# A selective scan on eight cores: four exchanged states, another order on ScalarE, and a first scan after two units

## The chip, the cores and the metric

The kernel runs on the 8 cores of one Trainium2 chip. Each core works on its own two images and exchanges nothing with the others. The metric is the device time of the slowest core in microseconds (us).

## What is computed

A block of a vision network with a state-space scan, on 16 images of 128 channels and 64 x 64 tokens. Cut to what matters here:

```python
h = conv1x1(x, fc1); h = silu(depthwise3x3(h))       # 256 channels
xi, z = split(conv1x1(h, in_proj)); xi = silu(xi)
for k in (forward, backward):                        # over the 4096 tokens
    dt, B, C = split(x_proj[k] @ xi)                 # 16 + 16 + 16 rows
    dt = softplus(dt_proj[k] @ dt + b)
    hs[n] = hs[n] * exp(dt * A[n]) + (dt * xi) * B[n]    # n = 0..15, token after token
    y += sum_n(hs[n] * C[n]) + D * xi
y = conv1x1(layernorm(y) * silu(z), out_proj)
out = conv1x1(layernorm(y), fc2) + x
```

## The kernel before

**Tiles.** The 256 inner channels are two halves of 128 partitions. The tokens of an image are eight windows of 512. A *step* is one window in one direction; a core has 2 images x 2 directions x 8 windows = 32 steps, numbered s = 0 to 31 (`walk`). Steps 0 to 7 are image 0 forward, 8 to 15 image 0 backward, and so on. A *unit* (q) is half a window, 256 tokens, for which TensorE makes convolution, xi and z; there are 32 units, and `plan_units` gives each step an early and a late one (steps 0 to 5), one late one (6 to 20) or none. `AHEAD = 5` units are made before the first step.

**A state in a step.** For each n of 16 states ScalarE makes `decay` = exp(dt A) (`decays`, L931), VectorE makes `u` = (dt x) B in PSUM (L1203) and runs the scan (L1210), once per half, GpSimd multiplies the result h by C (`hc`, L1335), and TensorE adds hc to y, turned, in `y_bank` (L514), three states later. `dtx_bank` holds dt x in PSUM, filled by ScalarE at the end of the step before (L905). decay, h and hc are rings of four states: a scan waits for the hc four states back, hc waits for y four states back.

**Exchanged states.** For the states in `SWAPPED` = (4, 7, 10) the places of u and decay are exchanged: GpSimd makes u for both halves in the decay ring (L1316, after hc of n - 3), and ScalarE writes the decays to the u bank in PSUM (`swapped_decays`, L951) once the scan before has freed it. VectorE then has only the scans. 

**The next step's dt** is made beside a step: low ranks (TensorE, L546), their copy and B, C to DRAM and back (ScalarE's queue, L883 to L899), dt projection (L556), Abs and Relu (L913, L914), Exp and Ln (L920, L922), sum and product with x (GpSimd, L1304, L1312).

**After a backward step** a window's y is normalized, gated with z, projected, normalized and projected again (`post1`, `post2`; steps 9 to 17 and 25 to 31). Statistics are VectorE's (L1180 to L1194), the inverse root and the shift GpSimd's (L1284 to L1289), normalizing ScalarE's (L992).

**Order.** Every engine's program is written out by hand; each engine works strictly in that order and waits on semaphores. xi and z of each unit go to DRAM by SP's queue, and xi comes back a window at a time with three weight tensors (`load_window`).

Of the kernel before, what the change touches and what calls it, by code (L numbers as in the profile page):

```python
# [31 lines left out]
P = 128  # L32
# [56 lines left out]
SWAPPED = (4, 7, 10)  # L89
# [94 lines left out]
def build(nc, d):  # L184

    ctx = ExitStack()
    with ctx:
# [39 lines left out]
        minus_one = sb("minus_one", [P, BLOCKS])  # L227
# [33 lines left out]
        var_eps = [sb(f"var_eps{i}", [P, BLOCKS]) for i in range(2)]  # L261
        rstd = [sb(f"rstd{i}", [P, BLOCKS]) for i in range(2)]
# [19 lines left out]


# [100 lines left out]
        def _(sp):  # L384
# [23 lines left out]
            def store_pre(q, b, hw):  # L408
# [5 lines left out]
                sp.dma_start(xi_to, xi_out[:, :, :]).then_inc(s_xi_st, 16)  # L414
                wait(sp, s_za, q + 1)
                sp.dma_start(z_to, z_out[:, :, :]).then_inc(s_z_st, 16)

            def load_window(s1, b, k, win, par, skips=0):
# [47 lines left out]
            pre_in(1)  # L466
            for q in range(AHEAD):
# [3 lines left out]
                if q == 1:  # L471
                    load_window(0, 0, 0, 0, 0)

            def step(st):
# [3 lines left out]
                if not st.last:  # L478
# [30 lines left out]
        def _(pe):  # L509
# [22 lines left out]
            def in_proj(bank, base, a, done):  # L532
# [3 lines left out]
                for c in range(HALVES):  # L536
                    last = mm(out, in_w[:, c, cols], hidden[:, c, :], start=(c == 0), stop=(c == HALVES - 1))
# [127 lines left out]
            conv_alone(1, 1)  # L665
# [4 lines left out]
            for q in range(AHEAD - 3):  # L670
                xi_alone(q, q % 2)
                z_alone(q, q % 2)
                conv_alone(q + 2, q % 2)

            pe.wait_ge(s_setup_act, 2)
            pe.wait_ge(s_setup_dve, SETUP_DVE)
            low_ranks(0, 0)
            q = AHEAD - 3
            xi_alone(q, q % 2)
            z_alone(q, q % 2)  # L680
            q = AHEAD - 1
            conv_alone(q, q % 2, 0, 8)
            dt_proj(0, 0)
            conv_alone(q, q % 2, 8)
            q = AHEAD - 2
            xi_alone(q, q % 2)
            dt_proj(0, 1)
            z_alone(q, q % 2)
            q = AHEAD - 1
            xi_alone(q, q % 2)  # L690
            z_alone(q, q % 2)
            pe.wait_ge(s_xia, AHEAD)
            pe.wait_ge(s_za, AHEAD)

            def project(st, n):
# [4 lines left out]
                if n == 1:  # L700
# [732 lines left out]
```

## Time and profile before

| what | value |
|---|---|
| median of 3 runs (lowest to highest) | 1965.13 us (1963.56 to 1981.42) |
| the profiled execution | 1969.61 us, span 1967.8 us |
| busy VectorE (DVE) | 1764.2 us (90%) |
| busy GpSimd (POOL) | 1657.6 us (84%) |
| busy TensorE (PE) | 1470.5 us (75%) |
| busy ScalarE (ACT) | 1269.3 us (65%) |

Times are of the slowest core's execution. An engine that is idle is waiting for a semaphore; the trace names the engine and line whose event came last, or "issue" where it finds none. Busy times of matmuls include pipelining, so a busy PE is not one at its peak. In names the buffer numbers are left out.

### The profile page before, as it was taken

How to read it: one execution, taken by the hardware profiler on the slowest of the kernel's cores; microseconds unless marked ns; L12 is line 12 of the kernel's file. 1: busy time of each engine (PE TensorE's matmuls, PEld its weight loads, DVE VectorE, ACT ScalarE, POOL GpSimd, SP SyncE). 2: the span in 40 equal slices, each digit the busy share in tenths (PEclk: the TensorE clock that was granted, in tenths of full speed). 3: DMA queues.
4: the chain of work that ended last, by engine and by line, in shares of the span. 5: the costliest groups of instructions: out<-in, count | busy, mean ns of one | idle time of the engine just before them, and what ended most of it. 6: DMA issues, size and time to landing. Idle time of an engine off the chain costs nothing.

```text
span 1967.8 us, 22693 instructions; the slowest of 8 cores (1952.4 to 1967.8 us)
## 1 busy us (share of the span) xinstructions
PE 1470.5 (75%) x7012; PEld 1113.8 (57%) x7012; DVE 1764.2 (90%) x2192; ACT 1269.3 (65%) x2117; POOL 1657.6 (84%) x868
## 2 busy tenths in 40 slices
PE   6889888897777778878798877765566666766665
PEld 5566666675555556655577655554344444544553
DVE  1089999889999999999999999999999999999991
ACT  1377777776667777677677666665555666656652
POOL 0188898888989998988999888999998989998982
PEclk9877787787888888888777777786766677877776
DMA  3455556555554545455565565544445445544430
GB/s 84 137 168 177 162 188 206 180 177 191 184 189 174 174 170 183 166 189 173 174 199 174 172 208 178 178 170 174 178 168 182 175 152 179 184 164 168 171 129 32
DMA packets 116957, 333.56 MB, mean 170 GB/s; under 512 B 48134, under 2 KB 65872, under 8 KB 84068
## 3 DMA queue, kind: packets, MB, share of 16 engines
q10 hardware_dynamic: 38912, 270.55, 39.0%
q1 hardware_dynamic: 77924, 61.56, 11.6%
q8 instruction: 55, 0.90, 0.2%
q14 instruction: 66, 0.54, 0.1%
HBM read 309.01 MB, written 23.07 MB: 169 GB/s over the span
## 4 chain that ended last, share of the span: by engine, by line
DVE 25%; PE 21%; issue 20%; POOL 18%; ACT 10%; DMA 4%; ACTq 1%; SPq 1%; DVEq 0%; POOLq 0%
DVE h L1210 18%; POOL hc L1335 14%; DVE u_bank L1203 7%; PE y_bank L514 4%; PE post_bank L524 3%; PE pre_bank L556 2%; PE u_bank L524 2%; PE post_bank L609 2%; PE pre_bank L546 2%; DMA dt_b<-in_dt_b 2%; POOL decay L1316 2%; ACT decay L931 1%; ACT u_bank L951 1%; ACT o L992 1%; POOL dt L1304 1%
## 5 line engine op out<-in xcount | busy, mean ns | idle before, releaser
L1335 POOL TENSOR_TENSOR hc<-h,bc_rows 128x1024 f32<-128x1024 f32 x512 | 1203.8, 2361 | 155.4 <-DVE h L1210 147.2
L1210 DVE TENSOR_TENSOR_SCAN h<-decay,carry,u_bank 128x512 f32<-128x512 f32 x728 | 888.6, 1262 | 6.8 <-ACT carry L945 6.6
L514 PE MATMUL y_bank<-ident,hc 128*128 128x128 f32 x4096 | 662.4, 319 | 195.5 <-POOL hc L1335 175.6
L514 PEld LDWEIGHTS y_bank<-ident,hc 128*128 128x128 f32 x4096 | 571.8, 165 | 359.7 <-POOL hc L1335 243.8
L931 ACT ACTIVATE decay<-dt,A 128x512 f32<-128x512 f32 x832 | 550.4, 713 | 70.3 <-DVE h L1210 67.4
L1203 DVE TENSOR_TENSOR u_bank<-dtx_bank,bc_rows 128x512 f32<-128x512 f32 x832 | 529.4, 682 | 58.9 <-ACT dtx_bank L905 57.9
L951 ACT ACTIVATE u_bank<-dt,A 128x512 f32<-128x512 f32 x192 | 130.3, 686 | 225.8 <-DVE h L1210 225.7
L1210 DVE TENSOR_TENSOR_SCAN h<-u_bank,carry,decay 128x512 f32<-128x512 f32 x168 | 205.0, 1261 | 50.0 <-issue 44.0
L1316 POOL TENSOR_TENSOR decay<-dtx,bc_rows 128x1024 f32<-128x1024 f32 x96 | 226.7, 2362 | 22.7 <-DMA bc_rows<-bc_scratch 22.7
L556 PE MATMUL pre_bank<-low_rows,dt_w 16*128 16x512 f32 x128 | 97.5, 851 | 99.0 <-ACT dt_lin L914 98.3
L546 PE MATMUL pre_bank<-xi,low_w 128*48 128x512 f32 x128 | 101.4, 939 | 90.4 <-ACT xi_out L858 50.1
L1304 POOL TENSOR_TENSOR dt<-dt_exp,dt_lin 128x512 f32<-128x512 f32 x64 | 81.6, 1276 | 90.1 <-ACT dt_exp L922 90.1
L524 PE MATMUL pre_bank<-x_halo,conv_w 128*128 128x256 f32 x540 | 145.3, 414 | 0.8 <-DMA x_halo<-in_x 0.8
L524 PE MATMUL post_bank<-x_halo,conv_w 128*128 128x256 f32 x432 | 122.6, 439 | 4.2 <-ACT xi_out L858 4.2
L1210 DVE TENSOR_TENSOR_SCAN h<-decay,u_bank 128x512 f32<-128x512 f32 x104 | 120.7, 1203 | 2.5 <-ACT carry L945 2.0
L524 PEld LDWEIGHTS pre_bank<-x_halo,conv_w 128*128 128x128 f32 x540 | 107.5, 210 | 15.4 <-DMA x_halo<-in_x 1.2
L524 PEld LDWEIGHTS post_bank<-x_halo,conv_w 128*128 128x128 f32 x432 | 92.2, 223 | 21.0 <-issue 7.3
L546 PEld LDWEIGHTS pre_bank<-xi,low_w 128*48 128x48 f32 x128 | 18.5, 170 | 135.5 <-issue 70.3
L556 PEld LDWEIGHTS pre_bank<-low_rows,dt_w 16*128 16x128 f32 x128 | 23.9, 232 | 116.0 <-ACT dt_lin L914 106.4
L1312 POOL TENSOR_TENSOR dtx<-dt,xi 128x512 f32<-128x512 f32 x64 | 81.9, 1281 | 0.0
L609 PE MATMUL post_bank<-out_w,gated 128*128 128x256 f32 x232 | 74.0, 454 | 4.4 <-ACT o L977 4.4
L514 PE MATMUL post_bank<-ident,o 128*128 128x128 f32 x116 | 29.0, 400 | 63.7 <-ACT o L992 63.7
(122 smaller groups left out, 1538.5 us busy)
## 6 DMA issues: line engine op xcount, KB each, us to landing
bc_rows<-bc_scratch ACTq DMA_DIRECT2D x256, 1024.0 KB, 5.2
xi<-xi_scratch SPq DMA_DIRECT2D x32, 512.0 KB, 5.6
xi_scratch<-xi_out SPq DMA_DIRECT2D x32, 256.0 KB, 3.3
z_scratch<-z_out SPq DMA_DIRECT2D x32, 256.0 KB, 4.3
z_in<-z_scratch SPq DMA_DIRECT2D x16, 512.0 KB, 5.1
x_in<-in_x SPq DMA_DIRECT2D x16, 256.0 KB, 5.7
out<-result SPq DMA_DIRECT2D x16, 256.0 KB, 2.7
x_halo<-in_x SPq DMA_DIRECT2D x28, 128.0 KB, 7.8
```

The costliest lines, as they stand in the source:

```text
L514: return mm(out, in_, ident[:, :], is_transpose=True, start=start, stop=True, skip_group_check=True)
L524: last = mm(out, conv_w[:, tap, a * P:(a + 1) * P], x_halo[par][:, dy:dy + ROWS, dx:dx + W], start=(tap == 0), stop=False)
L546: last = mm(pre_bank[0:LOW, :], low_w[:, c, :], xi[par][:, c, :], start=(c == 0), stop=(c == HALVES - 1))
L556: mm(pre_bank[:, :], dt_w[:, a * P:(a + 1) * P], low_rows[0:RANK, :], start=True, stop=True).then_inc(s_dtp, 1)
L609: mm(out, gated[:, c, j * P:(j + 1) * P], out_w[:, c, :], start=(c == 0), stop=False)
L931: last = run(decay[:, n % RING, a, :], dt[s % 2][:, a, :], ACT.Exp, scale=A[:, s // WINS % DIRS, a, n:n + 1])
L951: run(u_bank[a][:, :], dt[s % 2][:, a, :], ACT.Exp, scale=A[:, s // WINS % DIRS, a, n:n + 1]).then_inc(s_sdecay, 1)
L1203: V.tensor_tensor(u_bank[a][:, :], dtx_bank[a][:, :], bc_rows[:, n % C_RING, 0, :], ALU.mult).then_inc(done, 1)
L1210: V.tensor_tensor_scan(h[:, n % RING, a, way], rows[0], rows[1], 0.0 if st.fresh else carry[:, n, a:a + 1], ALU.mult, ALU.add).then_inc(do ...
L1304: G.tensor_tensor(dt[par][:, a, :], dt_exp[:, a, :], dt_lin[:, a, :], ALU.add).then_inc(s_dt, 1)
L1316: G.tensor_tensor(decay[:, n % RING, :, :], dtx[:, :, :], bc_rows[:, n % C_RING, 0, :].rearrange("p (a n) -> p a n", a=1).broadcast_to((P, ...
L1335: G.tensor_tensor(hc[:, n % RING, :, :], h[:, n % RING, :, :], bc_rows[:, n % C_RING, 1, :].rearrange("p (a n) -> p a n", a=1).broadcast_t ...
```

## The change

- `AHEAD` is 4. Only units 0 and 1 are made before the first scan, 2 and 3 inside step 0 (their convolutions go to the banks of `y_bank`). Steps 0 to 6 have two units. In step 0 the work for step 1's dt comes some states later on each engine.
- For image 0 (`is_direct`) ScalarE writes xi to the window buffer that the scan's work reads. SP stores it for the backward direction, but no longer loads windows 0 to 7; direction 0's weights are loaded once.
- The exchanged states differ by kind of step and carry the slot in which GpSimd makes u. Step 0 has none, steps with an early unit have three, all others four.
- ScalarE: the decays of the state behind an exchanged one are made ahead of the exchanged pair; several copies stand behind it.
- The first step's dt sum and product are VectorE's. Variance plus epsilon and the negated mean are ScalarE's (`moments_out`), where VectorE and GpSimd each had an operation.

```diff
-AHEAD = 5
+AHEAD = 4
+DIRECT = WINS
-SWAPPED = (4, 7, 10)
+EXCHANGED_EARLY = ((2, 15), (8, 4), (11, 8))
+EXCHANGED = ((4, 0), (6, 3), (8, 5), (11, 8))
+EXCHANGED_POST = ((4, 0), (6, 3), (8, 5), (10, 7))
...
+def exchanged(s):
+    if s == 0:
+        return ()
+    if UNITS[s][0] is not None:
+        return EXCHANGED_EARLY
+    return EXCHANGED_POST if s // WINS % DIRS else EXCHANGED
+def made_ahead(s, n):
+    return 3 <= n < STATES and is_swapped(s, n - 2) and not is_swapped(s, n)
+def made_after(s, n):
+    here = [(s, state) for state, slot in exchanged(s) if slot == n and slot < state]
+    if s + 1 < IMAGES * STEPS:
+        here += [(s + 1, state) for state, slot in exchanged(s + 1) if slot == n and slot > state]
+    return here
...
+        def xi_at(q):
+            if is_direct(q):
+                return xi[q // 2 % 2][:, :, q % 2 * HALF:(q % 2 + 1) * HALF]
+            return xi_out[:, :, :]
...
             def step(st):    # SP
-                if not st.last:
+                if not st.last and s + 1 >= DIRECT:
...
             def low_ranks(s1, par):
-                pe.wait_ge(s_xi_in, 64 * (s1 + 1))
+                pe.wait_ge(s_xi_in, xi_in_count(s1))
+                if s1 < DIRECT:
+                    pe.wait_ge(s_xia, 2 * s1 + 2)
...
+            def moments_out(i, p):
+                act.wait_ge(s_mom[i], BLOCKS * (p + 1))
+                wait(act, s_shift[i], p)
+                run(var_eps[i][:, :], moments[i][:, :, 1], ACT.Identity, bias=eps[:, 0:1]).then_inc(s_ve[i], 1)
+                run(negated[i][:, :], moments[i][:, :, 0], ACT.Copy, scale=-1.0).then_inc(s_neg[i], 1)
...
             def step(st):    # ScalarE
-                        if n + 2 not in SWAPPED:
+                        if not is_swapped(s, n + 2) and not made_ahead(s, n + 2):
                             decays(s, n + 2)
...
-                    if n + 1 in SWAPPED:
-                        swapped_decays(s, n + 1)
...
+                    if made_ahead(s, n + 3):
+                        decays(s, n + 3)
+                    if is_swapped(s, n + 1):
+                        swapped_decays(s, n + 1)
...
             def step(st):    # GpSimd
-                    if n + 3 in SWAPPED:
-                        make_u(st, n + 3)
-                    if st.post1 and n == 5:
-                        inverse_root(0, st.p1)
+                    for s1, n1 in made_after(st.s, n):
+                        make_u(s1, n1)
...
+                    if st.post1 and n == 10:
+                        inverse_root(0, st.p1)
+                    first_dt = 11 if st.first else 9
...
+                    first_dtx = 13 if st.first else 11
```

**Where instructions move.** TensorE, from the first in-projections on (u_bank: convolutions of the head; dtx_bank: xi; y_bank: z; pre_bank from xi: low ranks). Before:

```order
L537 MATMUL dtx_bank<-hidden,in_w 128x256 x4
L537 MATMUL y_bank<-hidden,in_w 128x256 x4
L524 MATMUL u_bank<-x_halo,conv_w 128x256 x9
L528 MATMUL u_bank<-edge_bits,split_w 128x256
L524 MATMUL u_bank<-x_halo,conv_w 128x256 x9
L528 MATMUL u_bank<-edge_bits,split_w 128x256
L537 MATMUL dtx_bank<-hidden,in_w 128x256 x4
L537 MATMUL y_bank<-hidden,in_w 128x256 x4
```

The same place of the changed program:

```order
L601 MATMUL dtx_bank<-hidden,in_w 128x256 x4
L601 MATMUL dtx_bank<-o,in_w 128x256 x4
L601 MATMUL y_bank<-hidden,in_w 128x256 x4
L612 MATMUL pre_bank<-xi,low_w 48x512 x2
L601 MATMUL y_bank<-o,in_w 128x256 x4
L622 MATMUL pre_bank<-low_rows,dt_w 128x512
L738 MATMUL post_bank<-low_rows,dt_w 128x512
L588 MATMUL y_bank<-x_halo,conv_w 128x256 x9
```

Low ranks and both dt projections now come before the convolutions of units 2 and 3, and those write to the bank of y.

ScalarE in a step with two units, from the table load ahead of an early unit's silu on (u_bank<-dt,A: the pair of an exchanged state). Before:

```order
L1064 ACT_TABLE_LOAD
L866 ACTIVATE hidden<-post_bank 128x512
L1066 ACT_TABLE_LOAD
L920 ACTIVATE dt_exp<-dt_exp 128x1024
L922 ACTIVATE dt_exp<-dt_exp 128x1024
L931 ACTIVATE decay<-dt,A 128x512 x2
L951 ACTIVATE u_bank<-dt,A 128x512 x2
```

Now:

```order
L1146 ACT_TABLE_LOAD
L925 ACTIVATE hidden<-post_bank 128x512
L1148 ACT_TABLE_LOAD
L992 ACTIVATE dt_exp<-dt_exp 128x1024
L994 ACTIVATE dt_exp<-dt_exp 128x1024
L971 DMA bc_rows<-bc_scratch 128x2048
L1003 ACTIVATE decay<-dt,A 128x512 x2
L1017 COPY carry<-h 128x4
L1003 ACTIVATE decay<-dt,A 128x512 x2
L1023 ACTIVATE u_bank<-dt,A 128x512 x2
```

The exchanged pair behind silu and softplus is now that of state 8 in place of 7, with two pairs of decays ahead of it.

GpSimd in step 29, which has two normalizations, from its first gate product to the first dt sum (decay<-dtx,bc_rows: u of an exchanged state). Before:

```order
L1297 TENSOR_TENSOR gated<-gated,z_in 128x2x256
L1335 TENSOR_TENSOR hc<-h,bc_rows 128x1024 x3
L1316 TENSOR_TENSOR decay<-dtx,bc_rows 128x1024
L1335 TENSOR_TENSOR hc<-h,bc_rows 128x1024
L1284 TENSOR_TENSOR rstd<-var_eps,minus_half 128x4
L1287 TENSOR_TENSOR var_eps<-moments,minus_one 128x4
L1289 TENSOR_TENSOR shift<-var_eps,rstd 128x4
L1335 TENSOR_TENSOR hc<-h,bc_rows 128x1024 x2
L1316 TENSOR_TENSOR decay<-dtx,bc_rows 128x1024
```

Now:

```order
L1360 TENSOR_TENSOR gated<-gated,z_in 128x2x256
L1395 TENSOR_TENSOR hc<-h,bc_rows 128x1024 x2
L1382 TENSOR_TENSOR decay<-dtx,bc_rows 128x1024
L1395 TENSOR_TENSOR hc<-h,bc_rows 128x1024 x2
L1382 TENSOR_TENSOR decay<-dtx,bc_rows 128x1024
L1395 TENSOR_TENSOR hc<-h,bc_rows 128x1024 x2
L1382 TENSOR_TENSOR decay<-dtx,bc_rows 128x1024
L1349 TENSOR_TENSOR rstd<-var_eps,minus_half 128x4
L1352 TENSOR_TENSOR shift<-negated,rstd 128x4
```

u of states 6, 8 and 10 (that of 4 stands ahead of this piece) follow each other with two hc between, and the first inverse root has moved out of the piece.

## Rows read from the trace of the kernel before

**Rows 1.** Busy time by stretch: us, PE, PEld, DVE, ACT, POOL, clock, DMA, GB/s.
```profile
0.00:98.00 98.00, 70.06 (x290) 54.06 (x291) 8.16 (x19) 25.84 (x46) 5.13 (x8) 0.95 0.39 109
98.00:155.60 57.60, 47.46 (x221) 37.90 (x219) 51.17 (x58) 41.48 (x66) 47.74 (x23) 0.79 0.57 176
155.60:444.90 289.30, 259.84 (x1220) 201.21 (x1220) 265.99 (x292) 216.00 (x341) 246.47 (x116) 0.80 0.57 182
444.90:605.30 160.40, 116.01 (x586) 88.14 (x586) 157.69 (x176) 107.63 (x172) 146.01 (x69) 0.85 0.55 182
605.30:1081.50 476.20, 384.80 (x1934) 297.32 (x1934) 453.22 (x615) 348.39 (x588) 433.79 (x246) 0.83 0.55 178
1081.50:1517.50 436.00, 298.33 (x1356) 220.41 (x1354) 425.42 (x476) 268.33 (x448) 395.06 (x188) 0.71 0.51 179
1517.50:1922.00 404.50, 266.42 (x1324) 197.23 (x1323) 396.85 (x535) 246.99 (x437) 373.00 (x210) 0.76 0.47 164
1922.00:1967.80 45.80, 27.54 (x88) 17.59 (x86) 5.73 (x30) 14.63 (x25) 10.36 (x14) 0.65 0.10 34
1303.90:1357.00 53.10, 29.84 (x138) 21.26 (x139) 53.10 (x60) 32.18 (x57) 49.24 (x24) 0.69 0.51 181
1689.10:1747.20 58.10, 38.47 (x194) 27.77 (x192) 57.13 (x79) 37.41 (x68) 54.16 (x32) 0.76 0.50 176
```
**Rows 2.** VectorE's waits over the span: us in total, times, longest us.
```profile
DVE u_bank L1203 <- ACT dtx_bank L905: 57.9, 1, 57.9
DVE h L1210 <- issue: 53.4, 20, 6.4
```
**Rows 3.** VectorE's timeline in step 1: start, us, work, idle before it.
```profile
165.08 1.27 DVE L1203 TENSOR_TENSOR u_bank<-dtx_bank,bc_rows 128x512 f32<-128x512 f32 x2
166.26 2.44 DVE L1210 TENSOR_TENSOR_SCAN h<-decay,carry,u_bank 128x512 f32<-128x512 f32 x2
...
182.93 2.46 DVE L1210 TENSOR_TENSOR_SCAN h<-u_bank,carry,decay 128x512 f32<-128x512 f32 x2 [4.80 <-issue]
```
**Rows 4.** GpSimd's timeline in step 19.
```profile
1227.13 2.35 POOL L1316 TENSOR_TENSOR decay<-dtx,bc_rows 128x1024 f32<-128x1024 f32 x1 [2.70 <-DMA bc_rows<-bc_scratch]
```
**Rows 5.** Groups of instructions: busy us, mean ns | idle before, releasers.
```profile
L1316 POOL TENSOR_TENSOR decay<-dtx,bc_rows 128x1024 f32<-128x1024 f32 x96 | 226.7, 2362 | 22.7 <-DMA bc_rows<-bc_scratch 22.7
L1210 DVE TENSOR_TENSOR_SCAN h<-u_bank,carry,decay 128x512 f32<-128x512 f32 x168 | 205.0, 1261 | 50.0 <-issue 44.0 <-ACT carry L945 4.6 <-POOL decay L1316 1.4
...
L1194 DVE TENSOR_TENSOR var_eps<-var_eps,moments 128x4 f32<-128x4 f32 x32 | 12.1, 380 | 0.3
...
L1287 POOL TENSOR_TENSOR var_eps<-moments,minus_one 128x4 f32<-128x4 f32 x32 | 6.5, 203 | 4.5
```
**Rows 6.** TensorE's timeline in the head.
```profile
37.67 1.97 PE L537 MATMUL dtx_bank<-hidden,in_w 128*128 128x256 f32 x8
...
41.20 4.05 PE L524 MATMUL u_bank<-x_halo,conv_w 128*128 128x256 f32 x18
...
60.75 1.92 PE L546 MATMUL pre_bank<-xi,low_w 128*48 128x512 f32 x4
...
69.70 1.12 PE L556 MATMUL pre_bank<-low_rows,dt_w 16*128 16x512 f32 x2
```
**Rows 7.** ScalarE's timeline in the head (ACTq: its DMA issues).
```profile
66.89 0.44 ACTq L899 DMA_DIRECT2D bc_rows<-bc_scratch  x1
...
70.86 0.69 ACT L913 ACTIVATE dt_exp<-pre_bank,dt_b 128x512 f32<-128x512 f32 x1 [3.18 <-PE pre_bank L556]
...
86.98 1.28 ACT L1030 ACT_TABLE_LOAD   x1
88.28 1.06 ACT L920 ACTIVATE dt_exp<-dt_exp 128x1024 f32<-128x1024 f32 x1
```
**Rows 8.** GpSimd's timeline in the head, the first dt sums; the two products took the same.
```profile
90.56 2.48 POOL L1304 TENSOR_TENSOR dt<-dt_exp,dt_lin 128x512 f32<-128x512 f32 x2 [90.11 <-ACT dt_exp L922]
```
**Rows 9.** VectorE's timeline at the first scans.
```profile
97.99 2.33 DVE L1210 TENSOR_TENSOR_SCAN h<-decay,u_bank 128x512 f32<-128x512 f32 x2 [0.49 <-ACT decay L931]
```

More of the change, by code:

```diff
@@ L159, in carries_for, with is_swapped @@
     return carries_before(s) + (n // 2 + 1 if s % WINS < WINS - 1 else 0)
+def exchanged(s):
[4 more added lines that the diff above has]
+    return EXCHANGED_POST if s // WINS % DIRS else EXCHANGED
+def is_swapped(s, n):
+    return any(n == state for state, _ in exchanged(s))
+def made_ahead(s, n):
[5 more added lines that the diff above has]
+    return here
 def swapped_before(count):
     s, n = divmod(count, STATES)
-    return s * len(SWAPPED) + sum(m < n for m in SWAPPED)
+    return sum(len(exchanged(t)) for t in range(s)) + (sum(state < n for state, _ in exchanged(s)) if n else 0)
 def plain_before(count):
@@ L261, in build @@
         var_eps = [sb(f"var_eps{i}", [P, BLOCKS]) for i in range(2)]
+        negated = [sb(f"negated{i}", [P, BLOCKS]) for i in range(2)]
         rstd = [sb(f"rstd{i}", [P, BLOCKS]) for i in range(2)]
@@ L536, in in_proj @@
                 for c in range(HALVES):
-                    last = mm(out, in_w[:, c, cols], hidden[:, c, :], start=(c == 0), stop=(c == HALVES - 1))
+                    last = mm(out, in_w[:, c, cols], of[:, c, :], start=(c == 0), stop=(c == HALVES - 1))
                 if a == HALVES - 1:
@@ L669, in _ @@
             last.then_inc(s_setup_pe, 1)
[L670 to L675, printed above, removed]
[L676 to L692 removed]
+            for q in (0, 1):
+                xi_alone(q, dtx_bank[q])
+            z_alone(0, z_banks[0])
+            low_ranks(0, 0)
+            z_alone(1, z_banks[1])
+            dt_proj(0, 0)
+            pe.wait_ge(s_setup_dve, SETUP_DVE)
+            mm(post_bank[:, :], dt_w[:, P:2 * P], low_rows[0:RANK, :], start=True, stop=True).then_inc(s_dtp, 1)
+            pe.wait_ge(s_za, 1)
+            conv_alone(2, z_banks[0])
+            pe.wait_ge(s_za, 2)
+            conv_alone(3, z_banks[1])
+            pe.wait_ge(s_lin, 2)
+            xi_alone(2, pre_bank)
+            z_alone(2, post_bank)
+            xi_alone(3, z_banks[0])
+            z_alone(3, z_banks[1])
             pe.wait_ge(s_za, AHEAD)
@@ L699, in project @@
                 s1, par = st.s + 1, 1 - st.parity
-                if n == 1:
+                if n == (3 if st.first else 1):
                     if st.finish is not None:
@@ L704, in project @@
                     low_ranks(s1, par)
-                if n in (3, 4):
-                    dt_proj(s1, n - 3)
+                first_dt = 5 if st.first else 3
+                if n in (first_dt, first_dt + 1):
+                    dt_proj(s1, n - first_dt)
             def step(st):
@@ L742, in step @@
                                 in_proj(post_bank, 0, a, s_xip)
-                        if n == 7:
+                        if n == (9 if st.first else 7):
                             pe.wait_ge(s_lin, 2 * (s + 1) + 2)
@@ L752, in step @@
                         slots, cuts = (LATE_SLOTS, LATE_CUTS) if st.early is None else (PUSHED_SLOTS, PUSHED_CUTS)
+                        if st.first:
+                            slots = range(10, 14)
                         if n == slots[0]:
@@ L1033, in _ @@
                 fill_dtx(0, a)
-            decays(0, 0)
-            decays(0, 1)
+            for n in (0, 1):
+                decays(0, n)
             def step(st):
@@ L1175, in _ @@
             dve.wait_ge(s_setup_dve, SETUP_DVE)
+            dve.wait_ge(s_ln, 1)
+            for a in range(HALVES):
+                V.tensor_tensor(dt[0][:, a, :], dt_exp[:, a, :], dt_lin[:, a, :], ALU.add).then_inc(s_dt, 1)
+            for a in range(HALVES):
+                dve.wait_ge(s_dt, a + 1)
+                V.tensor_tensor(dtx[:, a, :], dt[0][:, a, :], xi[0][:, a, :], ALU.mult).then_inc(s_dtx, 1)
             def norm_stats(i, src, p):
```

256 lines of the change are left out of this document (129 added, 127 removed).

## The prediction

> **What bounds the kernel now.** I first cut the trace into stretches at the first scan of a step and read the busy time by stage [rows 1]. The reader is to see three regions. Up to 98 us VectorE works 8.2 us: that is the head. From 98 to 1922 us lie 32 steps, and there VectorE is nearly always busy: 53.10 of 53.1 us in a plain step, 57.13 of 58.1 us in a step with two normalizations. After 1922 us comes a tail of 45.8 us. GpSimd is the second: 49.24 us in that plain step, 54.16 us in the other. So the order of limits is VectorE, then GpSimd with 3.9 us to spare per step, and neither ScalarE nor TensorE has an average that matters. Then I asked what VectorE waits for [rows 2]: once 57.9 us for the first dtx fill (the head), and 53.4 us in 20 pieces in front of a scan for which the trace names no releaser ("issue"). VectorE's own timeline in step 1 shows one of these [rows 3]: 4.80 us before the scan of state 7, an exchanged one, whose decays ScalarE writes to PSUM only behind silu and softplus.
>
> **The change, part by part.** The sum is made against the profiled execution, 1969.6 us with a span of 1967.8; the median shown, 1965.1, lies 4.5 us under it.
>
> *Head, 98 us now.* Before, five units are projected ahead of the first scan; now two. Up to the two convolutions nothing differs: TensorE reaches the first in-projection at 37.67 [rows 6]. From there: xi of units 0 and 1 and z of unit 0, 1.97 each, to 43.6; low ranks 1.92 to 45.5; z of unit 1 covers the copy of the low rows and ends at 47.5; a dt projection of 1.12 to 48.6, and as the second goes to a bank of its own, ScalarE's four Abs and Relu (0.69 each) follow without a pause, to 51.4 [rows 6, 7]. Two issues of B and C loads at 0.44 end at 52.3, a table load of 1.28 at 53.6 [rows 7]. From Exp (88.28) to the first scan (97.99) it was 9.71, of which GpSimd's four dt operations were 4.96 [rows 7 to 9]. VectorE now does these four with nothing else to do; its 512-wide multiplies take 0.64 each [rows 3], so 2.6. That makes 53.6 + 9.71 - 4.96 + 2.6 = 60.9; neighbours overlap by about 0.1 each, so **60**. Bounds: 57 if the fill and the decays overlap better, 64 if the weights or a load of B and C are late.
>
> *Step 0, 57.6 now.* It has no exchanged state: 53.1 + 3 x 1.18 = 56.6 for VectorE (1.18 is what the two multiplies of u take from start to start [rows 3]; a plain state is 3.54 and an exchanged one 2.36, as 13 and 3 of them make 53.1). But units 2 and 3 now fall into it. At 60 TensorE still owes half a convolution (5.5, from 4.05 for one of four halves [rows 6]) and four in-projections of 1.97, 13 us on top of the 47.5 it has in this step [rows 1]: 60.5, more than VectorE's 56.6. And it hits a narrow place: z of units 2 and 3 sits in the bank that collects y, so the first add of y waits for ScalarE's silu in state 5, about 23 us into the step; GpSimd's hc of state 4 needs that add (a ring of four), and VectorE's scan of state 8, due at 28 us, needs that hc. It fits by about 2 us at the head's clock of 0.95 and not at the 0.79 granted in this step [rows 1]. I take 4 us of stalls, and 2 more because dt times x now comes two states later (13 and 14) and the fill for step 1 stands behind it: **62.5**. Bounds 57 and 72.
>
> *Steps 1 to 5, 57.9 each now; step 6, 53.7 now.* Still three exchanged states, so VectorE's floor stays 53.1; the excess is the 4.80 of [rows 3]. State 8 is now exchanged in place of 7, so VectorE arrives one plain state later (3.54). ScalarE has one more pair of decays between softplus and the exchanged pair (that of state 10, drawn ahead: 1.25, an estimate from 0.69 for a pass over 512 columns [rows 7], twice, less 0.1) and that of state 7 ahead of silu, half covered by a wait of its own: 4.8 - 3.54 + 1.25 + 0.5 = 3.0 stay. So 56.1 each: 280.5 for 289.3. Step 6 has two units for the first time and becomes 56.1. If ScalarE is as late as now it is 57.9, if it is in time 53.1.
>
> *A fourth exchanged state, steps 7 to 31.* VectorE saves 1.18 per step, GpSimd gains one multiply of 2.36 [rows 5]. The exchanged scan itself is no dearer: 1261 ns [rows 5], where two plain ones, overlapping, take 2.44 [rows 3]. Plain step: VectorE 51.9, GpSimd 49.24 + 2.36 = 51.6. Both are then full; the cover that made GpSimd's work free is gone, so I take 0.7 for the unevenness: 52.6. In the normalizations VectorE loses an add of 380 ns and a memset per norm (0.8 per step with two), GpSimd a multiply of 203 ns [rows 5]; ScalarE gains four operations on 4 columns, covered by its idle 20 us. Step with two norms: VectorE 57.13 - 1.18 - 0.8 = 55.1; GpSimd 54.16 + 2.36 - 0.4 = 56.1. **GpSimd becomes the bound here**; with 0.9 for what it waits at the step's start, 57. For steps with one norm I take about the middle, 54. The waits of [rows 2] that lie here should go, because the exchanged pairs (4, 6, 8, 10) now stand ahead of copies and softplus in ScalarE's order.
>
> The 380 ns of that add are long for 4 columns: it stands in front of GpSimd's work. The Trainium skill (SBUF — State Buffer, Who interferes with whom) says that a VectorE instruction with two SBUF inputs waits for a whole GpSimd instruction that reads SBUF. By it the add would cost up to 2.36 each once GpSimd is full, and taking it out would be worth up to 4.7 us per step with two norms; by the row it is 0.8, and the sum keeps the row.
>
> *xi written straight into the scan's buffer* takes eight window loads and 21 weight loads from SP's queue and nothing from VectorE; TensorE's low ranks then wait for silu only. I count 0, since VectorE meets what follows from low ranks only at the next step's start. Without that cover each of seven steps could now hold such a wait as [rows 4] shows for another load, 2.70, and 19 us could be gained.
>
> **Sum.**
> - head 98 to 60, and step 0 57.6 to 62.5
> - steps 1 to 5: 289.3 to 280.5
> - steps 6 to 8: 160.4 to 56.1 + 2 x 52.6 = 161.3
> - steps 9 to 16 (seven with two norms): 476.2 to 54 + 7 x 57 = 453
> - steps 17 to 24: 436.0 to 55 + 7 x 52.6 = 423.2
> - steps 25 to 31: 404.5 to 54 + 5 x 57 + 54 = 393
> - tail 45.8 to 47.3, since GpSimd ends later behind the last scan
>
> These make 1880.8 for 1967.8: 87.0 less. Against the median that is 1965.1 - 87.0 = **1878 us**.
>
> **Rivals.**
> - *The head is given back.* TensorE's 13 us cannot be caught up while two units per step follow, and the lag stands until step 6. For: 52 of 58 us busy in steps 1 to 5 [rows 1]. Against: VectorE is two rings (eight states, 28 us) behind TensorE's oldest add. Price: step 0 at 72, and 57.9 again in steps 1 to 6, together 9.5 + 11 = 20: about 1899.
> - *GpSimd waits for B and C.* It already stood 2.70 us for a load before making u of an exchanged state [rows 4]. Such a wait was paid out of spare time; with 51.6 of 51.9 it would reach VectorE. In the 9 plain steps and half of it in 16 others: 24 + 22 = 46 at most, half of it likely: 1901, at most 1924.
> - *VectorE keeps the bound.* If ScalarE's new order takes away all waits and GpSimd's lag never reaches a scan: head 58, step 0 56.6, six steps at 53.1, two and seven plain ones at 51.9, steps with two norms at 55.1, and tail 45.8: 1822 span, about 1820 by the median.
> - *Slower.* u for an exchanged state comes late each time: GpSimd works in order, and with a full queue it reaches the multiply only when VectorE is already there. Place: the scan of each exchanged state from step 7 on. Price: up to 2.36 for each of four in 25 steps, 236 us. It decides from 3.5 us per step (87 / 25); at one us per state it gives 1978. Against it: u is begun three states ahead (one state is 3.5), as before.
>
> **Chances.** Forecast (1852 to 1895) 0.58; head given back 0.14; GpSimd waiting for loads 0.13; VectorE bound, under 1852, 0.11; slower or nearly so 0.04. The range takes the forecast and most of both middle rivals: 1849 to 1915. About 1% is what a measurement of this kernel can tell from no change. By these cases, faster by over 1% 0.93, within 1% 0.04, slower 0.03.
>
> **What would show it.** First scan near 60 us. VectorE's wait in front of the exchanged scans in steps 1 to 6 near 3 us instead of 4.8. In plain steps from 7 on a step of 52 to 53 us with GpSimd busy over 97%. In steps with two norms GpSimd with nearly no idle time and VectorE waiting some 2 us for it. I am wrong if step 0 and step 1 together take over 130 us (TensorE), if plain steps stay at 53 (the fourth exchange is not free), or if steps with two norms stay at 58 and above.

## The result and the profile after

The changed kernel takes 1882.28 us (median of 4 runs, 1876.13 to 1883.72), the kernel before 1964.35 on the same chip: a ratio of 0.956 (95% interval 0.950 to 0.963), 4.4% faster. The profiled execution took 1880.91 us, its span is 1879.1.

The busy time by stretch of the changed kernel, cut at first scans as in [rows 1] (us; busy us and instructions of PE, PEld, DVE, ACT, POOL; granted clock of TensorE, DMA share, GB/s). The last three rows are step 2, a plain step (20) and a step with two normalizations (29):

```profile
0.00:63.90 63.90, 43.92 (x154) 33.48 (x155) 10.69 (x23) 19.58 (x31) 0.20 (x4) 0.88 0.43 109
63.90:130.90 67.00, 65.11 (x291) 52.30 (x291) 54.93 (x64) 51.33 (x79) 43.53 (x21) 0.81 0.56 167
130.90:404.20 273.30, 246.53 (x1235) 193.63 (x1234) 266.11 (x291) 217.47 (x345) 243.99 (x115) 0.86 0.57 182
404.20:566.40 162.20, 138.89 (x638) 108.26 (x637) 155.38 (x171) 114.98 (x180) 150.51 (x71) 0.75 0.59 187
566.40:1021.40 455.00, 394.83 (x1934) 295.83 (x1933) 439.21 (x570) 355.42 (x619) 444.74 (x237) 0.83 0.57 188
1021.40:1443.90 422.50, 302.47 (x1360) 222.93 (x1358) 415.98 (x457) 269.55 (x449) 415.01 (x197) 0.71 0.54 183
1443.90:1833.50 389.60, 277.15 (x1323) 205.78 (x1322) 384.94 (x495) 253.01 (x463) 385.86 (x204) 0.75 0.49 170
1833.50:1879.10 45.60, 25.83 (x89) 16.65 (x87) 5.28 (x25) 15.69 (x31) 9.74 (x11) 0.69 0.11 34
...
187.30:242.30 55.00, 51.94 (x245) 40.40 (x244) 53.28 (x59) 43.11 (x69) 49.31 (x24) 0.79 0.54 172
1182.40:1234.50 52.10, 39.47 (x190) 29.72 (x190) 51.99 (x57) 35.86 (x60) 51.20 (x25) 0.80 0.53 183
1666.20:1722.60 56.40, 41.76 (x196) 30.11 (x195) 55.50 (x74) 38.35 (x72) 56.11 (x31) 0.74 0.52 180
```

Against [rows 1] and the sum of the prediction:

| stretch | before | forecast | after |
|---|---|---|---|
| head | 98.0 | 60 | 63.9 |
| step 0 | 57.6 | 62.5 | 67.0 |
| steps 1 to 5 | 289.3 | 280.5 | 273.3 |
| steps 6 to 8 | 160.4 | 161.3 | 162.2 |
| steps 9 to 16 | 476.2 | 453 | 455.0 |
| steps 17 to 24 | 436.0 | 423.2 | 422.5 |
| steps 25 to 31 | 404.5 | 393 | 389.6 |
| tail | 45.8 | 47.3 | 45.6 |

In the last row of the fence GpSimd is busy for 56.11 of 56.40 us and VectorE for 55.50: GpSimd is the bound of this step with two normalizations. In the plain step the two are level, 51.20 and 51.99 of 52.10. No run undoes the shorter head alone; its 34 us, of which step 0 takes 9 back, are read from these two traces.

VectorE's waits over the span, which answer to [rows 2] (the 57.9 us for the first fill are gone), and GpSimd's wait for B and C:

```profile
DVE h L1283 <- ACT carry L1017: 18.1, 13, 4.5
...
DVE h L1283 <- issue: 15.6, 19, 3.1
...
DVE h L1283 <- POOL decay L1382: 10.8, 10, 5.5
...
DVE u_bank L1276 <- ACT dtx_bank L977: 7.8, 3, 6.6
```
```profile
POOL decay L1382 <- DMA bc_rows<-bc_scratch: 5.5, 3, 4.7
```

Two more rows of the kernel before:

```profile
DVE h L1210 <- ACT carry L945: 13.2, 9, 2.5
...
DVE h L1210 <- POOL decay L1316: 3.1, 6, 1.2
```

The waits without a named releaser fell from 53.4 to 15.6 us. Little came up in their place: the waits for ScalarE's carry copies (the last columns of h, kept for the next window) grew from 13.2 to 18.1, those for GpSimd's u from 3.1 to 10.8.

### The profile page after: what moved, and what is told of

It is laid out like the page before. It is cut to its first block, busy times and chain, and to the rows that moved or that the text cites. A ratio compares the mean times of both kernels' runs of the same rounds, so it can differ in the third digit from the quotient of the medians.

```text
span 1879.1 us, 22740 instructions; the slowest of 8 cores (1864.1 to 1879.1 us)
## 1 busy us (share of the span) xinstructions
PE 1494.7 (80%) x7012; PEld 1128.9 (60%) x7012; DVE 1732.5 (92%) x2088; ACT 1297.0 (69%) x2191; POOL 1693.6 (90%) x854
## 3 DMA queue, kind: packets, MB, share of 16 engines
q1 hardware_dynamic: 72612, 56.90, 10.8%
## 4 chain that ended last, share of the span: by engine, by line
POOL 31%; issue 18%; PE 4%; ACT 2%; DMA 0%; DVE 0%; POOLq 0%; SPq 0%; ACTq 0%; DVEq 0%
POOL hc L1395 19%; POOL decay L1382 7%; POOL dt L1367 2%; PE y_bank L578 2%; POOL dtx L1377 1%; POOL rstd L1349 1%; POOL gated L1360 1%; DMA dt_b<-in_dt_b 0%; PE pre_bank L588 0%; PE pre_bank L612 0%; ACT o L1071 0%; ACT yt L1071 0%; DVE h L1283 0%; ACT decay L1003 0%; PE u_bank L675 0%
## 5 line engine op out<-in xcount | busy, mean ns | idle before, releaser
L578 PE MATMUL y_bank<-ident,hc 128*128 128x128 f32 x4096 | 685.2, 325 | 230.5 <-POOL hc L1395 209.7
L1283 DVE TENSOR_TENSOR_SCAN h<-decay,carry,u_bank 128x512 f32<-128x512 f32 x684 | 836.1, 1266 | 12.1 <-ACT carry L1017 12.1
L1003 ACT ACTIVATE decay<-dt,A 128x512 f32<-128x512 f32 x788 | 521.3, 713 | 76.8 <-DVE h L1283 55.5
L1276 DVE TENSOR_TENSOR u_bank<-dtx_bank,bc_rows 128x512 f32<-128x512 f32 x788 | 502.0, 684 | 7.8 <-ACT dtx_bank L977 7.8
L1382 POOL TENSOR_TENSOR decay<-dtx,bc_rows 128x1024 f32<-128x1024 f32 x118 | 278.9, 2363 | 5.5 <-DMA bc_rows<-bc_scratch 5.5
L1283 DVE TENSOR_TENSOR_SCAN h<-u_bank,carry,decay 128x512 f32<-128x512 f32 x212 | 258.7, 1263 | 16.8 <-issue 14.7
L1023 ACT ACTIVATE u_bank<-dt,A 128x512 f32<-128x512 f32 x236 | 161.4, 689 | 142.3 <-DVE h L1283 141.2
L588 PE MATMUL post_bank<-x_halo,conv_w 128*128 128x256 f32 x504 | 139.3, 429 | 12.8 <-ACT xi L917 10.2
L985 ACT ACTIVATE dt_exp<-pre_bank,dt_b 128x512 f32<-128x512 f32 x63 | 43.3, 687 | 73.9 <-PE pre_bank L622 73.6
L977 ACT COPY dtx_bank<-dtx 128x512 f32<-128x512 f32 x64 | 36.4, 588 | 47.2 <-DVE u_bank L1276 28.5
L612 PEld LDWEIGHTS pre_bank<-xi,low_w 128*48 128x48 f32 x128 | 17.4, 160 | 81.0 <-issue 45.6
```

The source lines that it names most:

```text
L578: return mm(out, in_, ident[:, :], is_transpose=True, start=start, stop=True, skip_group_check=True)
L588: last = mm(out, conv_w[:, tap, a * P:(a + 1) * P], x_halo[par][:, dy:dy + ROWS, dx:dx + W], start=(tap == 0), stop=False)
L612: last = mm(pre_bank[0:LOW, :], low_w[:, c, :], xi[par][:, c, :], start=(c == 0), stop=(c == HALVES - 1))
L1003: last = run(decay[:, n % RING, a, :], dt[s % 2][:, a, :], ACT.Exp, scale=A[:, s // WINS % DIRS, a, n:n + 1])
L1023: run(u_bank[a][:, :], dt[s % 2][:, a, :], ACT.Exp, scale=A[:, s // WINS % DIRS, a, n:n + 1]).then_inc(s_sdecay, 1)
L1276: V.tensor_tensor(u_bank[a][:, :], dtx_bank[a][:, :], bc_rows[:, n % C_RING, 0, :], ALU.mult).then_inc(done, 1)
```

## The experiments

**The variance back on VectorE.** Of the changed kernel only the norm's edit is undone (cut to its operations). The add stands directly behind the aggregates here; in the kernel before it stood behind the scan that follows them.

```diff
+ V.memset(var_eps, EPS)               # VectorE, then the aggregates
+ V.tensor_tensor(var_eps, var_eps, moments[:, :, 1], ALU.add)
+ G.tensor_tensor(negated, moments[:, :, 0], minus_one, ALU.mult)   # GpSimd
- moments_out(i, p)                    # ScalarE
```

> The changed kernel with variance plus epsilon back on VectorE (a memset and an add) and the negated mean back on GpSimd. Theory GpSimd: a step with two normalizations grows by what GpSimd gets, 2 x 0.2, and at most by VectorE's 0.8: +0.4 to 0.8 in each of 11 steps and less in five others, about +7 us, 1889. Rival by the rule of the Trainium skill on a VectorE operation with two SBUF inputs waiting for a whole GpSimd operation: up to 2 x 2.36 in each of those steps, +50 us, about 1934, with the add at 2 us and more instead of 0.38.

It took 1952.23 us, 0.993 of before (0.990 to 0.995): nearly the whole gain is gone. The group of these adds, and one of them in step 28, on VectorE and on GpSimd:

```profile
L1269 DVE TENSOR_TENSOR var_eps<-var_eps,moments 128x4 f32<-128x4 f32 x32 | 82.8, 2587 | 3.3
```
```profile
1676.73 5.56 DVE L1269 TENSOR_TENSOR var_eps<-var_eps,moments 128x4 f32<-128x4 f32 x1
```
```profile
1675.29 4.67 POOL L1398 TENSOR_TENSOR hc<-h,bc_rows 128x1024 f32<-128x1024 f32 x2
1679.93 2.34 POOL L1385 TENSOR_TENSOR decay<-dtx,bc_rows 128x1024 f32<-128x1024 f32 x1
```

The adds are busy for 82.8 us, where the changed kernel has none, and the median is 70 us longer than the changed kernel's. In the kernel before they took 12.1 [rows 5]. The one shown ends at 1682.29, 0.02 us after the third of GpSimd's multiplies (1682.27). The add counts as busy and shows no idle time: no list of waits finds it. The others are like it: each of the 29 that took over 0.2 us ended within 0.03 us of the end of a GpSimd operation, and three took 0.16 with none beside them. The theory GpSimd (+7) fell, and so did the reading of [rows 5] behind it. A view of that one line of the kernel before shows that its mean of 380 ns was of two kinds (least, median, longest in ns):

```profile
L1194 DVE TENSOR_TENSOR var_eps<-var_eps,moments x32: 129/140/1277, 625.7 to 1953.0; 128x4 f32<-128x4 f32 x32
```

0.14 us where GpSimd paused, and 0.77 to 1.28 in eleven places where it did not, as here in step 27, where the add ends at 1651.99 and GpSimd's u at 1651.97:

```profile
1651.20 0.79 DVE L1194 TENSOR_TENSOR var_eps<-var_eps,moments 128x4 f32<-128x4 f32 x1
```
```profile
1649.62 2.35 POOL L1316 TENSOR_TENSOR decay<-dtx,bc_rows 128x1024 f32<-128x1024 f32 x1
```

The rule of the Trainium skill that the prediction weighed (SBUF — State Buffer, Who interferes with whom) is what the trace of this run shows, with one difference: by the skill the operation that comes second waits until the first one ends, and here it waited for up to three in a row. In other places it got in behind the first, as in step 9 after 0.65 us; what decides is not shown.

**The same with one input.**

```diff
- V.memset(var_eps, EPS)
- V.tensor_tensor(var_eps, var_eps, moments[:, :, 1], ALU.add)
+ V.tensor_scalar(var_eps, moments[:, :, 1], EPS, None, ALU.add)
```

> The kernel of norm_back (1952 us) with one edit: VectorE makes variance plus epsilon by adding a constant, so the operation reads one tensor in SBUF instead of two, and the memset is gone. Theory port: only an operation with two SBUF inputs waits for GpSimd; the new one takes 0.1 to 0.2 us, and the time falls to 1883 to 1890. Rival: any small VectorE operation at this place would wait (for the aggregate ahead of it, or for GpSimd): 2 us and more each, 1940 to 1952.

1947.66 us, 0.989 of before (0.985 to 0.992); the operation is nearly as slow as the one with two inputs:

```profile
L1267 DVE TENSOR_SCALAR var_eps<-moments 128x4 f32<-128x4 f32 x32 | 71.4, 2232 | 1.1
...
L1265 DVE BATCH_NORM_AGGREGATE moments<-stats 128x2 f32<-128x6 f32 x128 | 12.1, 157 | 1.1
```

So "two inputs" was too narrow; the rival's "any small operation" is too wide, as the four aggregates right ahead of it stayed at 157 ns in the mean and 183 at most. The Trainium skill (VectorE: DVE Perf Modes, Mode 2×_2P — use both read ports for one tensor) says that an fp32 addition of a constant from SBUF to SBUF uses both read ports if its outermost extent is even; here that is 4, and the trace agrees so far as the operation waits for GpSimd like the one with two inputs. Which ports it used no run shows.

**Two parts of the change alone, and together, on the kernel before.** The first run exchanges four states, the second has the norm's edit, the third both. The norm's edit brings its later slots along: the inverse root in slot 10 for 5, normalize in 12 for 8. In the first and the third:

```diff
-SWAPPED = (4, 7, 10)
+SWAPPED = (4, 6, 8, 10)
```

> The kernel before with one edit: states 4, 6, 8, 10 exchanged instead of 4, 7, 10, in every step; the variance is still added on VectorE. Theory port: VectorE's add with two SBUF inputs ends only when GpSimd pauses; with four exchanged states GpSimd is full in the steps with normalizations, and the adds there go from 0.14 or 0.8 us to 1.7 and more, up to 5.5, about +60 us for 29 of them; what plain steps save (about 10 us) is outweighed: about 2010, slower than before. Rival, the sum of the prediction: the add stays at 0.38, VectorE saves 1.18 per step where GpSimd has room, 17 us gained: 1947.

1973.43 us beside 1971.78 of the kernel before: 1.000 (0.998 to 1.002).

```profile
L1194 DVE TENSOR_TENSOR var_eps<-var_eps,moments 128x4 f32<-128x4 f32 x32 | 57.5, 1797 | 0.3
```
```profile
DVE h L1210 <- ACT carry L945: 58.4, 37, 3.3
```

The adds grew from 12.1 to 57.5 us, at the place in the program that they had before. Neither number was met, but the mechanism was: a fourth exchanged state saves 32 x 1.18 = 38 us, the adds take 45 more, and VectorE is busy for 1772.2 us where it was 1764.2. Waits moved too: those without a named releaser fell to 5.6 us, those for the carry copies grew to the 58.4 shown, from 13.2. Steps 27 to 30 were 60.7 to 60.8 us each, against 58.2 to 59.8 before.

> The kernel before with one edit: variance plus epsilon and the negated mean made by ScalarE, in the changed kernel's slots; three exchanged states as before. Theory port and the prediction's sum agree here: VectorE loses 12.1 us of adds and 2.0 us of memsets and is the bound, so about -12 us, 1952. If the slots of the inverse root (five states later) cost something: 1955 to 1965.

1980.26 us, 1.004 (1.002 to 1.006): slightly slower, where 12 us less was expected. In steps 26 to 30 VectorE's busy time fell from some 57.2 to 56.4, and the step only from some 58.7 to 58.0, as 1.0 to 1.9 us of waiting in front of an exchanged scan stayed. In steps 10 to 14 waits of 1.8 to 3.4 us for ScalarE's carry stood in front of state 14: normalize now stands, and waits for GpSimd, in slot 12, ahead of the carry copy of slot 13.

> The kernel before with both edits, norms on ScalarE and four exchanged states, in ScalarE's old order and with the old head. Theory port: the two edits need each other; together they give what neither gives alone: steps with two normalizations 57.9 to about 56.5, plain 53.1 to 52.5, in all about -30 us, 1934. Rival additive: the result is the sum of the two edits alone, whatever these are (if the four alone lose 45 and the norms gain 12, about 1997).

1956.70 us, 0.991 (0.988 to 0.995). The two edits do need each other: 0 and +8 us alone, some -15 together. Half of the expected 30 is missing. The list of VectorE's waits shows one reason:

```profile
DVE h L1221 <- ACT carry L946: 87.8, 48, 3.8
```

Of these 87.8 us, 33.2 lie in steps 0 to 6, where the changed kernel exchanges other states or none, and 27.7 in steps 10 to 16. ScalarE's old order is not the whole reason: the run old_order below has it too, with the new states, and waits 37.9 us for carry copies. What else holds them up was not shown. On the core of this list the head, too, took 110.2 us, granted 0.83; on six others it took 98 to 100, granted 0.95 to 0.97.

**Three and five exchanged states** from step 7 on, in the changed kernel.

```diff
-EXCHANGED = ((4, 0), (6, 3), (8, 5), (11, 8))          # and EXCHANGED_POST
+EXCHANGED = ((4, 0), (8, 5), (11, 8))                   # three_states
+EXCHANGED = ((4, 0), (6, 3), (8, 5), (10, 7), (12, 9))  # five_states
```

> The changed kernel (1882.3 us) with three exchanged states instead of four in steps 7 to 31: state 6 is again VectorE's. Theory GpSimd: in steps with two normalizations GpSimd sets the pace, so giving VectorE 1.18 us back there costs next to nothing (VectorE 55.4 + 1.2 = 56.6 against 56.4 now), and only the seven plain steps (52.2 to 53.2) and the steps with one normalization pay: +10 to +13 us, about 1894. Rival VectorE: every step pays 1.18, 25 x 1.18 = +29, about 1912. Rival order: the gain of steps 7 to 31 came from ScalarE's order alone, and the fourth exchange brought nothing: 1882 to 1885.

1906.89 us, 0.969 (0.966 to 0.972).

> The changed kernel with five exchanged states (4, 6, 8, 10, 12) in steps 7 to 31. Theory GpSimd: one more multiply of 2.36 on an engine that is already full: plain steps 52.2 to about 54.0, steps with two normalizations 56.4 to about 58.6, in all about +50 us, 1932. Rival VectorE: VectorE saves another 1.18 per step, -29 us, 1853.

1915.18 us, 0.973 (0.971 to 0.976). A plain step and one with two normalizations, of three and then of five (columns as above):

```profile
1195.80:1248.80 53.00, 39.64 (x190) 30.31 (x190) 53.00 (x59) 36.00 (x60) 49.19 (x24) 0.81 0.51 180
1626.70:1683.20 56.50, 39.42 (x196) 28.84 (x195) 56.43 (x76) 38.16 (x72) 53.91 (x30) 0.74 0.52 180
```
```profile
1198.00:1251.60 53.60, 39.72 (x191) 30.59 (x192) 51.16 (x56) 36.13 (x60) 53.60 (x26) 0.81 0.50 179
1638.70:1697.40 58.70, 41.56 (x195) 28.96 (x193) 54.35 (x72) 38.41 (x72) 58.41 (x32) 0.76 0.49 173
```

With three VectorE is full in both, with five GpSimd is (53.60 of 53.60, 58.41 of 58.70), and the plain step is shortest with four (52.1). In steps 26 to 30 three and four give nearly the same (56.5 and 56.3 us each, medians of the cores), as theory GpSimd said. Its totals were missed all the same, and that of three lies nearer to the 1912 of rival VectorE (VectorE was busy for 26.9 us more): five gave +33 and not +50, because plain steps grew by 1.4 and not 1.8 and steps 10 to 14 were longer than GpSimd's bound in the changed kernel already; three gave +25 and not +12, because steps 10 to 16 grew by 26.4, four waits of 4 us in front of state 4 among it. Why these are rarer with four states I did not follow.

**ScalarE's order, and which states.** The first kernel has the old order with the new states, the second the new order with the old states in steps 1 to 6.

```diff
-                    if made_ahead(s, n + 3):
-                        decays(s, n + 3)
...
-EXCHANGED_EARLY = ((2, 15), (8, 4), (11, 8))
+EXCHANGED_EARLY = ((4, 1), (7, 4), (10, 7))
```

> The changed kernel with ScalarE's order around the exchanged pairs as it was: no decays made ahead, and the exchanged pair directly behind the carry copy of its slot, ahead of loads, silu and copies. Theory GpSimd: the order matters little once four states are exchanged, since GpSimd sets the pace: 0 to +10 us, at most 1892. Rival order: the waits of the kernel before in front of exchanged scans (29 of its 53.4 us lay in steps 6 to 31) come back in full and more: +30 to +40, about 1917.

1886.58 us, 0.960 (0.957 to 0.963): not to be told from the changed kernel's 0.956. The new order is no gain as a whole. It helps plain steps (18 to 23: 53.4 to 53.8 us in the old order, 52.1 to 52.7 in the new) and costs in steps 1 to 6 (53.0 to 54.2 in the old, 53.5 to 56.4 in the new; part of this is TensorE's clock, see the last experiment).

> The changed kernel with the old exchanged states 4, 7, 10 in steps 1 to 6 instead of 2, 8, 11, ScalarE's new order kept. Theory of the prediction: state 8 in place of 7 is what took the wait in front of the exchanged scan away; with 7 VectorE comes one plain state earlier (3.54) and the wait returns, 3 to 5 us in each of six steps: +20, about 1902. Rival: these steps are faster for another reason, +3 at most, 1885.

1909.58 us, 0.966 (0.962 to 0.970), 27 more. Steps 1 to 6 were 58.8 to 59.9 us, the wait in front of exchanged scans 5.5 to 6.7. The theory holds: in the new order it is the choice of states that pays there.

**xi through DRAM again.**

```diff
-DIRECT = WINS
+DIRECT = 2
...
+                if st.finish is not None and s < WINS:   # SP stores at the head of a step
+                    pre_out(st.finish)
```

> The changed kernel with xi written straight to the scan's buffer for windows 0 and 1 only; windows 2 to 7 of image 0 go through DRAM again, stored at the head of SP's work for a step and loaded right behind. Forecast of the prediction: writing xi straight is worth nothing, low ranks have a step's time: 1880 to 1886. Rival: with two units ahead there is no such time; xi is ready in slot 0, and a store and a load (medians 4.0 and 6.1 us) put TensorE's low ranks some 11 us later, ahead of its adds of y, so that each of six steps loses 3 to 10 us: 1900 to 1940.

1934.60 us, 0.980 (0.976 to 0.984), 52 more. Steps 1 to 7 took 435.4 us, 378.9 in the changed kernel. TensorE and ScalarE in step 2, and VectorE's next scan:

```profile
201.81 3.62 PE L614 MATMUL pre_bank<-xi,low_w 128*48 128x512 f32 x4 [10.96 <-DMA dt_b<-in_dt_b]
```
```profile
205.46 0.58 ACT L957 COPY low_rows<-pre_bank 48x512 f32<-48x512 f32 x1 [9.68 <-PE pre_bank L614]
...
208.15 1.28 ACT L1025 ACTIVATE u_bank<-dt,A 128x512 f32<-128x512 f32 x2
```
```profile
209.01 1.28 DVE L1285 TENSOR_TENSOR_SCAN h<-u_bank,carry,decay 128x512 f32<-128x512 f32 x1 [10.10 <-issue]
```

TensorE stands 10.96 us for the window's load, whose last piece is a weight tensor (dt_b) that this run loads again with each such window. ScalarE stands 9.68 us for the low ranks, and behind that copy in its queue are the decays of the exchanged state 2. The "issue" in VectorE's row is this.

**Step 0.** In the changed kernel VectorE waits 4.50 us for a carry copy, behind two waits of ScalarE for the dt projection, while GpSimd waits for y:

```profile
94.83 0.69 ACT L985 ACTIVATE dt_exp<-pre_bank,dt_b 128x512 f32<-128x512 f32 x1 [5.36 <-PE pre_bank L622]
...
99.93 0.69 ACT L985 ACTIVATE dt_exp<-pre_bank,dt_b 128x512 f32<-128x512 f32 x1 [2.61 <-PE pre_bank L622]
...
102.31 0.19 ACT L1017 COPY carry<-h 128x4 f32<-128x4 f32 x1
```
```profile
102.63 2.33 DVE L1283 TENSOR_TENSOR_SCAN h<-decay,u_bank 128x512 f32<-128x512 f32 x2 [4.50 <-ACT carry L1017]
```
```profile
101.24 2.35 POOL L1395 TENSOR_TENSOR hc<-h,bc_rows 128x1024 f32<-128x1024 f32 x1 [2.71 <-PE y_bank L578]
```

```diff
-                    if n % 2 == 1:
+                    if st.first and n == 8:
+                        keep_carry(st, 9)
+                    elif n % 2 == 1 and not (st.first and n == 9):
                         keep_carry(st, n)
```

> The changed kernel with one edit in step 0: ScalarE copies the carry of states 6 and 7 one slot earlier, ahead of the second Abs and Relu, for which it waits on TensorE's dt projection. Theory order: VectorE's 4.5 us in front of the scan of state 10 was only this copy standing in line; step 0 goes from 67.1 to 62.6. Rival TensorE: TensorE is busy for 65.1 of these 67.1 us, its adds of y come late, GpSimd's hc with them, and the ring holds VectorE instead: step 0 stays at 65.5 to 67. The whole time moves by at most 4.5 us, so the step is what counts.

1880.06 us, 0.953 (0.950 to 0.956), the same. For the step itself the kernel with three states is the fair comparison, since its program differs from the changed kernel's from step 7 on only, and both were granted 0.95 there; the rows are head and step 0 of that kernel, then step 0 with the early copy:

```profile
0.00:59.60 59.60, 39.33 (x169) 31.11 (x170) 10.64 (x22) 19.54 (x31) 0.20 (x4) 1.00 0.47 118
59.60:122.90 63.30, 55.64 (x282) 44.92 (x281) 55.00 (x64) 51.34 (x79) 41.95 (x20) 0.95 0.54 172
```
```profile
61.20:126.00 64.80, 55.46 (x282) 43.96 (x281) 54.97 (x64) 51.38 (x79) 41.91 (x20) 0.95 0.53 167
```

The early copy gains nothing: the wait in front of state 10 is gone, and one of 3.3 us stands in front of state 12. What goes with a shorter step 0 is TensorE's clock: the same program takes 59.6 + 63.3 at 1.00 and 0.95, and 63.9 + 67.0 at 0.88 and 0.81, eight us more. The eight cores of the changed kernel's own execution say the same: head and step 0 took 58.8 to 60.8 and 63.3 to 64.9 us on the six cores that were granted 1.00 and 0.92 to 0.95, 63.9 and 67.1 on the two that were granted some 0.88 and 0.81.

**A version with what was learnt.** Steps 1 to 6 with the new states in the old order; u of the first exchanged state a slot later in steps 8, 16 and 24; the carry copy of states 10 and 11 ahead of the first normalize; step 0 as above.

```diff
+                    if st.first and n == 8 or st.post1 and n == 12:
+                        keep_carry(st, n + 1)
...
+    return ((4, 1),) + states[1:] if s % WINS == 0 else states
```

> The changed kernel with four edits. Steps 1 to 6 have ScalarE's old order with the new states (53.0 to 53.6 a step in old_order, 53.5 to 56.4 now): -7. The first u of steps 8, 16 and 24 one slot later, behind its load of B and C: -6. The carry copy of states 10 and 11 ahead of the first normalize, which waits for GpSimd: VectorE's 1.4 to 3.4 us in front of state 14 in steps 10 to 14 go, -7, and less where GpSimd sets the pace. The carry of step 0 as in carry_step0: 0 to -4. In all 1860 to 1868. Rival: GpSimd holds steps 10 to 16 anyway and TensorE step 0, only the first two edits pay: 1870 to 1875.

1870.90 us (1869.14 to 1874.88), 0.949 (0.946 to 0.952), beside 1880.06 (1877.19 to 1880.84) of the kernel with the early copy on the same chip: some 9 us faster, half a per cent. The number is the rival's, but only a part of it came the rival's way. Step 2, and step 10 with two normalizations:

```profile
181.90:235.70 53.80, 51.87 (x245) 40.55 (x244) 53.20 (x60) 42.86 (x69) 49.32 (x24) 0.79 0.61 190
610.20:665.50 55.30, 44.68 (x240) 33.60 (x240) 55.23 (x74) 44.54 (x80) 55.01 (x31) 0.94 0.56 192
```

At the same clock of 0.79 step 2 takes 53.8 and not 55.0. Step 10 takes 55.3 and not 57.1, but it was granted 0.94 here and 0.79 there. Over the eight cores of each profiled execution, every core cut at its own first scans, the medians are (us; clock granted):

| steps | changed kernel | early copy | this version |
|---|---|---|---|
| 0 | 64.6 (0.92) | 64.6 (0.92) | 66.2 (0.85) |
| 1 to 6 | 324.5 (0.92) | 323.5 (0.93) | 321.3 (0.90) |
| 8 | 53.7 | 54.2 | 53.9 |
| 10 to 16 | 401.1 (0.93) | 404.5 (0.92) | 396.1 (0.94) |

So the larger part, 5 to 8 us, comes from steps 10 to 16, where the rival expected nothing: VectorE's waits in front of state 14 are gone. Steps 1 to 6 give 2 to 3 us. Step 8 gained nothing, as the edit was aimed at the wrong place: it moves u of the first exchanged state, and the wait for B and C stands in front of u of the fourth, here and in the changed kernel:

```profile
533.56 2.34 POOL L1392 TENSOR_TENSOR decay<-dtx,bc_rows 128x1024 f32<-128x1024 f32 x1 [2.92 <-DMA bc_rows<-bc_scratch]
```
```profile
543.48 2.34 POOL L1382 TENSOR_TENSOR decay<-dtx,bc_rows 128x1024 f32<-128x1024 f32 x1 [4.73 <-DMA bc_rows<-bc_scratch]
```

## Why the prediction was right, and where its steps were not

The time (1878 forecast, 1882 measured), its range and its sign held. That it came so close is luck in part: head and step 0 were 8.4 us longer than the sum has them, steps 1 to 5, 25 to 31 and the tail 12.3 shorter. Of the steps behind it, some held and some did not.

- **GpSimd becomes the bound** in steps with two normalizations: held; 56.4 in steps 27 to 30 where 57 was said, and GpSimd stands 0.3 us where 0.9 was said. Five states made them longer, three no shorter. In steps 10 to 16, of 55.5 to 59.9 us, GpSimd is busy for 392.6 of 401.3 us, most loosely in step 13, where VectorE stood 3.1 us in front of an exchanged scan and 1.4 for a carry copy. The plain step came out at 52.1 to 52.7 for 52.6.
- **The head**: every piece was there, but TensorE's durations were taken from [rows 6], and this core was granted 0.88. Those rows were not at the head's mean of 0.95, as the prediction has it, but at 1.00, which is what the stretches from 19 to 60 and from 60 to 86 us of the kernel before were granted. At 1.00 the changed program began its first scan at 59.6, where 60 was said.
- **Step 0**: mis-sized by 4.5 us at 0.81 (63.3 for 62.5 at 0.95). VectorE is busy for 54.9 us, where 56.6 was said, and waits 12.1, where 6 was said. I had named the ring of hc; what VectorE's rows name is ScalarE's carry copy (5.5 us) and the fill of dtx (6.6, where 2 was said). The carry copy's part fell to 2.3 us at 0.95; taking the copy out of line moved it on, so TensorE's late projections and y, 65.1 of 67.0 us busy, are its likelier cause. That was not shown by a run that lightens TensorE. The fill has another cause, as it took 6.0 at 0.95 too: VectorE ended state 15 at 123.13, GpSimd dt times x only at 127.48, and ScalarE's copy began at 129.11, behind a pair of decays.
- **Steps 1 to 5**: "3.0 stay" was too much; 3.1, 1.7, 1.7, 0.3 and 0.3 stayed, 1.4 in the mean. The first three were granted 0.79 to 0.81, the last two 0.97 and 0.94. That the states chosen do it was right.
- **xi straight to the buffer, "I count 0, since VectorE meets what follows from low ranks only at the next step's start"**: this step failed. It meets them in the same step, through ScalarE's queue. The sum is untouched, since the edit was in place, but it is worth some 52 us to a kernel that has two units ahead, not 19.
- **The norm's edit at 0.8 us per step "by the row"**: the term of the sum stands, as the row was of the kernel before. The reading was wrong: the row is a mean over adds that met a pause of GpSimd and adds that did not, and the fourth exchanged state takes pauses away. The edit keeps 70 us from being lost; the 4.7 us that the rule of the Trainium skill (SBUF — State Buffer, Who interferes with whom) gave were nearer than the 0.8 of the row (steps 27 to 30 of norm_back: 62.8 for 56.4, 6.4 each).
- **"The waits of [rows 2] that lie here should go"** by ScalarE's order: they became fewer, but the order as a whole brought nothing that can be measured.
- The rivals: GpSimd's wait for B and C is real at one place (4.7 us in step 8), not at 25. Of the head nothing was given back after step 0.

## What to carry to other kernels

Ask of each edit that looks free what happens if it alone is left out: two that were counted at nothing and at 0.8 us a step carried 50 and 70 us of this change. When an engine is filled up, look first for the short operations on its neighbour that used to slip into its pauses, and read the least, median and longest duration of such a group, not its mean. Where each engine works in order, a wait without a named releaser is found by reading what stands ahead in the queue of the engine that writes the operand.

## What was not expected of the hardware

A VectorE operation on four columns took up to 5.70 us behind three GpSimd multiplies (2.36 each) that followed each other without a pause. Additions of two tensors (up to 5.60) and of a constant (5.70) did this; batch-norm statistics (0.41 us, 0.43 at most) and aggregates (0.16, 0.19 at most) kept their duration. And the clock granted to TensorE differed between executions of one program and between cores of one execution, 0.88 and 1.00 over the head, 0.81 and 0.95 over step 0; where it was lower, step 1 began up to eight us later.
